# A two-layer block on eight cores: another opening order, gates in three slots, the end finished from PSUM

## The chip, the cores and the metric

The kernel runs as one program on the 8 cores of a Trainium2 chip. Each core takes one of the 8 sequences of the input and computes all of it; the cores exchange nothing, but they run at once and share the chip's memory. The metric is the device time of the slowest core in microseconds (us), median of several runs.

A core has TensorE (PE; PEld is its weight load), VectorE (DVE), ScalarE (ACT), GpSimd (POOL) and the SyncE queue (SP), which here issues every transfer. SBUF is the on-chip memory of 128 partitions, PSUM the memory that PE writes its products to; POOL's instructions here use SBUF only. Each engine takes its instructions strictly in the order in which they were written, and engines wait for one another through counting semaphores.

## The reference

Two layers; in each, `x = x + s * silu(f)`, where `s` is a sequence mixer and `f` a mixture of experts, both of the layer-normalised x:

```
xn = layernorm(x)                                  # x: (8, 512, 256) f32
# layer 0, mixer: 8 kv heads x 2 query heads of 128
q, k, v = xn @ Wq, xn @ Wk, xn @ Wv;  log_g = log_sigmoid(6.906768 + xn @ Wg)
a = (q.k / sqrt(128))**2 * exp(cumsum(log_g)[t] - cumsum(log_g)[s]), causal
s = (a @ v / (sum(a) + 1e-6)) @ Wc + bc
# layer 0, experts: 32 routed (6 chosen from 4 of 8 groups), 2 x 128 shared columns
f = shared + sum_e gate[t, e] * relu(xn @ W1[e].T)**2 @ W2[e].T
# layer 1, mixer: 3-tap convolution + gated cumulative sums
s = conv(xn) + (cumsum((xn @ Wu.T + bu) * gates) * ((xn @ Wv.T + bv) * gates)) @ Wu
# layer 1, experts: 16 routed (4 chosen), 4 x 128 shared columns
f = shared / 5 + 4/5 * sum_e w[t, e] * (silu(xn @ we1[e]) * (xn @ we3[e])) @ we2[e]
```

## The kernel before, in words

A core's x is kept as 256 features (2 chunks of 128 partitions) by 512 tokens. Every large product is made three times, from operands that are split into a high and a low part (`w_hi`, `w_lo`, `xn_hi`, `xn_lo`): hi*hi, hi*lo, lo*hi, the helper `product3` (L94 to L96), one product of 128x512 each. ACT copies the high part (L752 for weights), POOL or DVE subtracts to get the low part (L1418 on POOL, L980 on DVE).

Weights come in pieces through three raw slots and six split slots. SP loads a piece (L349) when the low part of the piece three before it is done.

**Opening.** The tokens also come token-major (`x_tok`, 4 tiles of 128 tokens), in two transfers (L387). DVE takes mean and variance (L987, L991), ACT Ln and Exp (L765, L767), DVE one Newton step on 128x2 numbers (L997 to L1003) and the normalised tokens (L1006). PE warms up with ten dummy products (L437) and transposes the tokens (L445). ACT writes `xn_hi` (L772), DVE `xn_lo` (L1010), and POOL adds the two up again to `xn` (L1469), which the router's products read (L474). Then PE goes through `values` (v for a tile of tokens), `project` (q and k of a head) and the sums of the log gates in an order written out by hand (L676 to L690). The log gates are a chain of small 128x32 operations on DVE (L1057 to L1073), each waiting for the one before; PE needs its end in `decay_sums` (L584, L585), DVE makes running sums of that (L1078 to L1089), and PE spreads them in `turn_g` (L590, L591). From that ACT makes the decays (L803), POOL masks them (L1425 to L1433) and the scores of head 0 are decayed on DVE (L1197). `weigh_high` of head 0 (L535) waits for all eight low parts of v.

**Attention.** Eight heads in an order written by hand; PE is busy without a break there.

**Stage 0, 34 experts.** For expert e PE makes the inner product z (6 products of 128x512), ACT relu (L853), POOL multiplies by the expert's gate row (L1450), DVE by z again (L1249), ACT and DVE split the result (L847, L1234), PE makes the outer product (6 more). z runs three experts ahead. The gate rows lie in DRAM; a pair of experts' rows is broadcast over 128 partitions in one transfer of 512 KB (`load_gates`, L373), into one of two slots of a pair each. SP issues the load of pair n + 1 when the experts of pair n - 1 are gated, in a row with the weight loads.

**After it.** Residual, layer norm, layer 1's mixer (products `mix`), 20 experts of stage 1 with two inner products each, and the end: silu of the sum (L872), times `mixed` (L1263), plus x, for chunk 0 on POOL (L1496), for chunk 1 on DVE (L1288), and two transfers of the output (L428).

## Time and profile before

| | us |
|---|---|
| median of 3 runs (lowest, highest) | 390.67 (388.94, 391.84) |
| the profiled execution | 393.35 |
| its span on the slowest core, core 4 | 391.5 |
| span of cores 0 to 3 | 375.8 to 380.0 |
| span of cores 4 to 7 | 387.1 to 391.5 |
| core 4: PE, DVE, ACT, POOL busy | 363.9, 254.7, 233.3, 202.2 |

The profiled execution is 2.68 us over the median and 1.9 us over its own span. The profile is one execution; every time in it counts from the core's first instruction. A row of the chain or the timeline has start, length, engine, line and operation; in square brackets stands how long the engine was idle before it and what ended that.

### The profile page before, as it was taken

How to read it: one execution, taken by the hardware profiler on the slowest of the kernel's cores; microseconds unless marked ns; L12 is line 12 of the kernel's file. 1: busy time of each engine (PE TensorE's matmuls, PEld its weight loads, DVE VectorE, ACT ScalarE, POOL GpSimd, SP SyncE). 2: the span in 40 equal slices, each digit the busy share in tenths (PEclk: the TensorE clock that was granted, in tenths of full speed). 3: DMA queues.
4: the chain of work that ended last, by engine and by line, in shares of the span. 5: the costliest groups of instructions: out<-in, count | busy, mean ns of one | idle time of the engine just before them, and what ended most of it. 6: DMA issues, size and time to landing. Idle time of an engine off the chain costs nothing.

```text
span 391.5 us, 5216 instructions; the slowest of 8 cores (375.8 to 391.5 us)
## 1 busy us (share of the span) xinstructions
PE 363.9 (93%) x1731; PEld 302.7 (77%) x1731; DVE 254.7 (65%) x454; ACT 233.3 (60%) x429; POOL 202.2 (52%) x188
## 2 busy tenths in 40 slices
PE   5789899999999999999998979998899999999993
PEld 5667788888888898888876758776697787888882
DVE  4485558897797977776664564556569949453444
ACT  3335878978788796665654545555668434445431
POOL 2731747557464665626874375675013437645621
PEclk9999999999999999999999989999999999999999
DMA  6231342212202101348757748875202285777401
GB/s 156 56 118 43 80 73 78 67 37 59 83 28 55 54 2 28 57 115 199 190 151 190 139 148 167 179 186 138 74 3 80 68 218 163 157 185 148 103 0 54
DMA packets 17498, 40.38 MB, mean 103 GB/s; under 512 B 2528, under 2 KB 3264, under 8 KB 17472
## 3 DMA queue, kind: packets, MB, share of 16 engines
q1 hardware_dynamic: 17472, 40.05, 41.5%
q8 instruction: 14, 0.23, 0.2%
q14 instruction: 12, 0.10, 0.1%
HBM read 39.40 MB, written 0.64 MB: 102 GB/s over the span
## 4 chain that ended last, share of the span: by engine, by line
PE 50%; DVE 16%; POOL 10%; issue 8%; DMA 8%; ACT 6%; SPq 1%; POOLq 0%; ACTq 0%; DVEq 0%
PE ring_ps L94 9%; PE ring_ps L96 8%; PE ring_ps L95 8%; POOL scratch L1450 7%; DMA scratch<-gates 4%; POOL w_lo L1418 3%; PE acc_ps L536 2%; PE one_ps L560 2%; PE one_ps L544 2%; PE acc_ps L553 2%; PE one_ps L94 2%; PE acc_ps L535 2%; DMA w_raw<-in_w_e 2%; PE acc_ps L94 2%; PE one_ps L96 2%
## 5 line engine op out<-in xcount | busy, mean ns | idle before, releaser
L1450 POOL TENSOR_TENSOR scratch<-scratch 128x512 f32<-128x512 f32 x48 | 64.7, 1348 | 72.8 <-DMA scratch<-gates 36.8
L94 PE MATMUL ring_ps<-xn_hi,w_hi 128*128 128x512 f32 (+1 forms) x208 | 82.5, 397 | 6.1 <-POOL w_lo L1418 4.8
L1418 POOL TENSOR_TENSOR w_lo<-w_raw,w_hi 128x512 fp32r<-128x512 f32 (+1 forms) x42 | 65.8, 1571 | 36.5 <-ACT w_hi L752 36.4
L95 PE MATMUL ring_ps<-xn_lo,w_hi 128*128 128x512 f32 (+1 forms) x208 | 80.5, 387 | 0.0
L96 PE MATMUL ring_ps<-xn_hi,w_lo 128*128 128x512 f32 (+1 forms) x208 | 80.4, 387 | 0.0
L1439 POOL TENSOR_TENSOR a_lo<-scratch,a_hi 128x512 fp32r<-128x512 f32 (+2 forms) x48 | 55.6, 1175 | 30.9 <-ACT scratch L823 30.9
L94 PEld LDWEIGHTS ring_ps<-xn_hi,w_hi 128*128 128x128 f32 x208 | 39.3, 189 | 16.3 <-issue 8.1
L752 ACT ACTIVATE w_hi<-w_raw 128x512 fp32r<-128x512 f32 (+1 forms) x69 | 48.8, 710 | 4.9 <-DMA w_raw<-in_w_e 4.5
L847 ACT ACTIVATE a_hi<-ring_ps 128x512 fp32r<-128x512 f32 x34 | 20.4, 599 | 44.4 <-DVE ring_ps L1249 43.5
L96 PEld LDWEIGHTS ring_ps<-xn_hi,w_lo 128*128 128x128 f32 x208 | 39.2, 189 | 8.3
L94 PE MATMUL acc_ps<-a_hi,w_hi 128*128 128x512 f32 x108 | 43.2, 400 | 2.5 <-DVE a_lo L1234 2.5
L95 PEld LDWEIGHTS ring_ps<-xn_lo,w_hi 128*128 128x128 f32 x208 | 39.3, 189 | 6.7
L95 PE MATMUL acc_ps<-a_lo,w_hi 128*128 128x512 f32 x108 | 42.6, 394 | 0.0
L96 PE MATMUL acc_ps<-a_hi,w_lo 128*128 128x512 f32 x108 | 42.6, 394 | 0.0
L1249 DVE TENSOR_TENSOR ring_ps<-scratch,ring_ps 128x512 f32<-128x512 f32 x32 | 22.2, 694 | 30.2 <-POOL scratch L1450 30.0
L1197 DVE TENSOR_TENSOR ring_ps<-ring_ps,scratch 128x512 f32<-128x512 f32 (+2 forms) x48 | 28.2, 603 | 19.6 <-PE ring_ps L96 18.1
L853 ACT ACTIVATE scratch<-ring_ps 128x512 f32<-128x512 f32 x54 | 32.0, 592 | 10.7 <-PE ring_ps L96 10.5
L1234 DVE TENSOR_TENSOR a_lo<-ring_ps,a_hi 128x512 fp32r<-128x512 f32 x34 | 23.4, 689 | 11.8 <-ACT a_hi L847 10.9
L847 ACT ACTIVATE a_hi<-scratch 128x512 fp32r<-128x512 f32 x20 | 12.6, 632 | 30.8 <-DVE scratch L1249 26.3
L821 ACT ACTIVATE a_hi<-ring_ps 128x512 fp32r<-128x512 f32 (+2 forms) x48 | 25.5, 530 | 7.9 <-DVE ring_ps L1197 7.3
L1249 DVE TENSOR_TENSOR scratch<-scratch,ring_ps 128x512 f32<-128x512 f32 x16 | 11.0, 685 | 25.9 <-POOL scratch L1450 25.9
L94 PEld LDWEIGHTS acc_ps<-a_hi,w_hi 128*128 128x128 f32 x108 | 20.4, 189 | 9.2 <-DVE a_lo L1234 5.1
(223 smaller groups left out, 734.5 us busy)
## 6 DMA issues: line engine op xcount, KB each, us to landing
scratch<-gates SPq DMA_DIRECT2D x24, 512.0 KB, 6.3
w_raw<-in_w_e SPq DMA_DIRECT2D x34, 256.0 KB, 4.2
w_raw<-in_w_e SPq DMA_DIRECT2D x20, 384.0 KB, 4.0
w_raw<-in_w_qk SPq DMA_DIRECT2D x8, 384.0 KB, 5.7
wc_raw<-in_w_c SPq DMA_DIRECT2D x8, 256.0 KB, 3.0
scratch<-g_rows SPq DMA_DIRECT2D x7, 256.0 KB, 5.2
w_raw<-in_w_v SPq DMA_DIRECT2D x4, 256.0 KB, 4.4
w_raw<-in_w_mix SPq DMA_DIRECT2D x3, 256.0 KB, 3.9
```

Of the source, the lines that this page charges most:

```text
L94: pe.matmul(out, w_hi, x_hi, start=first, stop=False)
L95: pe.matmul(out, w_hi, x_lo, start=False, stop=False)
L96: return pe.matmul(out, w_lo, x_hi, start=False, stop=last)
L752: act.activation(w_hi[:, p % W_SLOTS, 0:width], w_raw[:, p % RAW_SLOTS, 0:width], ACT.Copy).then_inc(w_hi_ready, 1)
L821: act.activation(a_hi[:, there], score, ACT.Square, scale=DH ** -0.5).then_inc(a_hi_ready, 1)
L847: act.activation(h_slot(a_hi, e), h_plain(ex, e), ACT.Copy).then_inc(ex.h_hi_ready, 1)
L853: act.activation(e_act[:, e % E_SLOTS], ex.z_bank(e), ACT.Silu if ex.stage else ACT.Relu).then_inc(ex.act_ready, 1)
L1197: dve.tensor_tensor(score, score, decay[:, h % 2, at:at + width], ALU.mult).then_inc(decayed, 1)
L1249: dve.tensor_tensor(h_out, act_in, z_in, ALU.mult).then_inc(ex.h_ready, 1)
L1418: pool.tensor_tensor(w_lo[:, p % W_SLOTS, 0:width], w_raw[:, p % RAW_SLOTS, 0:width], w_hi[:, p % W_SLOTS, 0:width].bitcast(F32), ALU.subt ...
L1439: pool.tensor_tensor(a_lo[:, at:at + width], att[:, at:at + width], a_hi[:, at:at + width].bitcast(F32), ALU.subtract).then_inc(a_ready, 1)
L1450: pool.tensor_tensor(act_io, act_io, ex.e_gate[:, r % 4], ALU.mult).then_inc(ex.gated, 1)
```

## The change

Five edits in one kernel:

- **Tokens.** `x_tok` comes in four transfers of one tile each, instead of two. Eleven dummy products instead of ten, and two and three more of them after the transposes of tiles 1 and 3.
- **PSUM operands.** `dev` (the first guess of the deviation) and `q2` (the square in the log gates' series) lie in PSUM instead of SBUF. The Newton step has three operations instead of four. ACT copies `xn` from the transposed tokens in PSUM; POOL's two additions go.
- **Order.** PE: the third projection of head 0 and the fourth tile of `values` before `decay_sums`, and the first tile of part 1 before `turn_g`. DVE: the chain of the log gates is cut into four pieces with splits in between, and two more splits come ahead of the running sums. `weigh_high` of head 0 waits for seven of the eight low parts, the last being waited for by its second query head.
- **Gates.** Stage 0 has three slots of gate pairs (stage 1 keeps two). Two pairs are loaded when the last decay is applied; the third slot lies over buffers of the attention, so a wait for the last division stands ahead of it.
- **End.** In stage 1 silu and the product with `mixed` for chunk 1 stay in PSUM, the last addition is made in halves, and chunk 1 leaves in two transfers.

```diff
-WARM_UP, WARM_NORM = 10, 14
+WARM_UP, WARM_TURN, WARM_NORM = 11, (0, 2, 0, 3), 14
...
+G_SLOTS = (3, 2)
...
-        z, absz, u, den, ratio, q2, poly, logg = dec[0:8]
+        z, absz, u, den, ratio, poly, logg = dec[0:7]
+        q2 = acc_ps[:, 0, 0:small]
...
-        dev, dev_fix = (scratch[:, LN_NEWT + n * TT:LN_NEWT + (n + 1) * TT] for n in (2, 3))
+        dev, dev_fix = acc_ps[:, :, 0:TT // 2], scratch[:, LN_NEWT + 2 * TT:LN_NEWT + 3 * TT]
...
-        e_gate0, e_gate1 = area(2 * E_SLOTS * T, 4, T), area(MIX_SUM, 4, T)
+        e_gate0, e_gate1 = area(2 * E_SLOTS * T, 2 * G_SLOTS[0], T), area(MIX_SUM, 2 * G_SLOTS[1], T)
...
-                after(sp, ex.gated, 2 * (n - 1))
-                slot = n % 2
+                after(sp, ex.gated, 2 * (n + 1 - ex.pairs))
+                slot = n % ex.pairs
...
-                    if r is not None and r % 2 == 0 and r + 2 < ex.n_routed:
-                        load_gates(ex, r // 2 + 1)
+                    if r is not None and r % 2 == 0 and r + 2 * ex.pairs - 2 < ex.n_routed:
+                        load_gates(ex, r // 2 + ex.pairs - 1)
                     if nxt < len(PIECES):
                         load_w(nxt)
 
-            for n in range(HALVES):
-                tiles = slice(n * TT // 2, (n + 1) * TT // 2)
-                sp.dma_start(x_tok[:, tiles], a["x_tok"].rearrange("(t p) d -> p t d", p=P)[:, tiles]).then_inc(tok_loaded[n], 16)
+            for t in range(TT):
+                sp.dma_start(x_tok[:, t], a["x_tok"][t * P:(t + 1) * P, :]).then_inc(tok_loaded[t], 16)
...
             sp.wait_ge(decayed, QH * NTILE)
             load_gates(ex0, 0)
+            load_gates(ex0, 1)
+            sp.wait_ge(fixed, 3 * QH)
...
-            for k in range(KC):
-                sp.wait_ge(x_out[k], 1)
-                sp.dma_start(out[:, k], x[:, k]).then_inc(out_stored, 16)
-            sp.wait_ge(out_stored, 16 * KC)
+            sp.wait_ge(x_out[0], 1)
+            sp.dma_start(out[:, 0], x[:, 0]).then_inc(out_stored, 16)
+            for n in range(HALVES):
+                sp.wait_ge(x_out[1], n + 1)
+                sp.dma_start(out[:, 1, half(n)], x[:, 1, half(n)]).then_inc(out_stored, 16)
+            sp.wait_ge(out_stored, 16 * (1 + HALVES))
...
                     mm.then_inc(tok_turned, 1)
+                    keep_warm(WARM_TURN[t], ring_ps[:, 3])
...
                 if i == 0:
+                    pe.wait_ge(v_ready, 2 * TT - 1)
+                    pe.wait_ge(g_t_ready, 1)
+                if i == 1:
                     pe.wait_ge(v_ready, 2 * TT)
...
-            decay_sums()
             project(0, 2)
             values(0, [3])
+            decay_sums()
+            values(1, [0])
...
-                    act.activation(dev[:, there], moments[:, there, 1], ACT.Ln, bias=eps_ln[:, :]).then_inc(tok_ln, 1)
+                    act.activation(dev[:, n], moments[:, there, 1], ACT.Ln, bias=eps_ln[:, :]).then_inc(tok_ln, 1)
                     act.wait_ge(tok_ln, n + 1)
-                    act.activation(dev[:, there], dev[:, there], ACT.Exp, scale=-0.5).then_inc(tok_dev, 1)
+                    act.activation(dev[:, n], dev[:, n], ACT.Exp, scale=-0.5).then_inc(tok_dev, 1)
...
+                for n in range(HALVES):
+                    act.wait_ge(xn_ready, n + 1)
+                    act.activation(xn[:, :, half(n)], turned(n), ACT.Copy).then_inc(normed, 1)
...
-                        act.activation(silu[:, k, tok], acc_ps[:, k, tok], ACT.Silu).then_inc(silu_ready, 1)
+                        act.activation((acc_ps if ex.stage else silu)[:, k, tok], acc_ps[:, k, tok], ACT.Silu).then_inc(silu_ready, 1)
...
-                    d, f, v = dev[:, there], dev_fix[:, there], moments[:, there, 1]
+                    d, f, v = dev[:, n], dev_fix[:, there], moments[:, there, 1]
...
-                    dve.wait_ge(tok_newton, 4 * n + 1)
-                    dve.tensor_tensor(f, f, d, ALU.mult).then_inc(tok_newton, 1)
-                    dve.wait_ge(tok_newton, 4 * n + 2)
-                    dve.scalar_tensor_tensor(out=f, in0=f, scalar=-3.0, in1=d, op0=ALU.add, op1=ALU.mult).then_inc(tok_newton, 1)
-                    dve.wait_ge(tok_newton, 4 * n + 3)
-                    dve.tensor_scalar(f, f, -0.5, None, ALU.mult).then_inc(tok_newton, 1)
-                    dve.wait_ge(tok_newton, 4 * n + 4)
+                    dve.wait_ge(tok_newton, 3 * n + 1)
+                    dve.scalar_tensor_tensor(out=f, in0=f, scalar=-0.5, in1=d, op0=ALU.mult, op1=ALU.mult).then_inc(tok_newton, 1)
+                    dve.wait_ge(tok_newton, 3 * n + 2)
+                    dve.scalar_tensor_tensor(out=f, in0=f, scalar=1.5, in1=d, op0=ALU.add, op1=ALU.mult).then_inc(tok_newton, 1)
+                    dve.wait_ge(tok_newton, 3 * n + 3)
...
-            def log_gates():
+            def log_gates_ratio():
...
-                for odd in (15, 13, 11, 9, 7, 5, 3):
+
+            def log_gates_series(odds):
+                for odd in odds:
                     link(dve.scalar_tensor_tensor(out=poly[:, :], in0=poly[:, :], scalar=1.0 / odd, in1=q2[:, :], op0=ALU.add, op1=ALU.mult))
+
+            def log_gates_last():
...
-                    gain(k, slice(0, T), HALVES + 1 + k + 1)
-                last = KC - 1
+                    dve.wait_ge(silu_ready, HALVES + 1 + k + 1)
+                    dve.tensor_tensor(acc_ps[:, k] if k == last else mixed[:, k], mixed[:, k], acc_ps[:, k], ALU.mult).then_inc(gained, 1)
                 dve.wait_ge(gained, HALVES + 1 + KC)
-                dve.tensor_tensor(x[:, last], x[:, last], mixed[:, last], ALU.add).then_inc(x_out[last], 1)
+                for tok in (half(0), half(1)):
+                    dve.tensor_tensor(x[:, last, tok], x[:, last, tok], acc_ps[:, last, tok], ALU.add).then_inc(x_out[last], 1)
...
-            log_gates()
+            log_gates_ratio()
             v_low(0, [1])
+            log_gates_series((15, 13, 11))
             qk_low(0, 0)
+            log_gates_series((9, 7, 5, 3))
             qk_low(0, 1)
-            sum_gates()
+            log_gates_last()
             v_low(0, [2])
             qk_low(0, 2)
+            sum_gates()
             v_low(0, [3])
+            v_low(1, [0])
             copy_g()
-            v_low(1, [0])
...
-            for n in range(HALVES):
-                pool.wait_ge(xn_ready, n + 1)
-                pool.tensor_tensor(xn[:, :, half(n)], xn_hi[:, :, half(n)].bitcast(F32), xn_lo[:, :, half(n)].bitcast(F32),
-                                   ALU.add).then_inc(normed, 1)```

Three places of the order that each engine gets. A row has the line (of its own kernel), the operation with output and inputs, the size, and what it waits for; row numbers are left out.

DVE in the opening, from the logits (`scratch` holds the log gates' numbers) to the copy of the sums, before:

```order
L1064 TENSOR_SCALAR scratch<-scratch 128x32 [waits dec_u_ready]
L1065 RECIPROCAL scratch<-scratch 128x32 [waits dec_steps]
L1066 TENSOR_TENSOR scratch<-scratch 128x32 [waits dec_steps]
L1067 TENSOR_TENSOR scratch<-scratch 128x32 [waits dec_steps]
L1068 TENSOR_SCALAR scratch<-scratch 128x32 [waits dec_steps]
L1070 SCALAR_TENSOR_TENSOR scratch<-scratch 128x32 [waits dec_steps] x7
L1071 SCALAR_TENSOR_TENSOR scratch<-scratch 128x32 [waits dec_steps]
L1072 TENSOR_SCALAR scratch<-scratch 128x32 [waits dec_steps]
L1073 SCALAR_TENSOR_TENSOR scratch<-scratch 128x32 [waits dec_steps]
L1099 TENSOR_TENSOR v_lo<-ring_ps,v_hi 128x512 [waits v_hi_ready]
L1187 TENSOR_TENSOR qk_lo<-ring_ps,qk_hi 128x512 [waits qk_hi_ready] x2
L1078 MEMSET scratch 128x32
```

and now, from the square on:

```order
L1077 TENSOR_TENSOR acc_ps<-scratch 128x32 [waits dec_steps]
L1078 TENSOR_SCALAR scratch<-acc_ps 128x32 [waits dec_steps]
L1113 TENSOR_TENSOR v_lo<-ring_ps,v_hi 128x512 [waits v_hi_ready,dec_steps]
L1082 SCALAR_TENSOR_TENSOR scratch<-scratch,acc_ps 128x32
L1082 SCALAR_TENSOR_TENSOR scratch<-scratch,acc_ps 128x32 [waits dec_steps] x2
L1201 TENSOR_TENSOR qk_lo<-ring_ps,qk_hi 128x512 [waits qk_hi_ready,dec_steps]
L1082 SCALAR_TENSOR_TENSOR scratch<-scratch,acc_ps 128x32
L1082 SCALAR_TENSOR_TENSOR scratch<-scratch,acc_ps 128x32 [waits dec_steps] x3
L1201 TENSOR_TENSOR qk_lo<-ring_ps,qk_hi 128x512 [waits qk_hi_ready,dec_steps]
L1085 SCALAR_TENSOR_TENSOR scratch<-scratch 128x32
L1086 TENSOR_SCALAR scratch<-scratch 128x32 [waits dec_steps]
L1087 SCALAR_TENSOR_TENSOR scratch<-scratch 128x32 [waits dec_steps]
```

Three splits of 128x512 that stood behind the chain stand inside it, and the seven operations of the series read one operand from PSUM.

PE at the sums of the log gates (L94 to L96 before and L95 to L97 now are `product3`; `ring_ps<-w_hi` is `values`, `ring_ps<-xn_hi` is `project`), before:

```order
L584 MATMUL one_ps<-scratch,upto 128x32 [waits logg_ready]
L585 MATMUL one_ps<-scratch,ones 128x32
L94 MATMUL ring_ps<-xn_hi,w_hi 128x512 [waits qk_ready]
...
L94 MATMUL ring_ps<-w_hi,xn_hi 128x512 [waits w_lo_pool,v_ready,xn_ready]
...
L590 MATMUL one_ps<-ident,scratch 128x128 [waits g_ready]
L591 MATMUL one_ps<-scratch,ones 128x512
L94 MATMUL acc_ps<-w_hi,xn_hi 128x512 [waits w_lo_pool,log_out,xn_ready]
```

and now:

```order
L95 MATMUL ring_ps<-xn_hi,w_hi 128x512 [waits qk_ready]
...
L95 MATMUL ring_ps<-w_hi,xn_hi 128x512 [waits w_lo_pool,v_ready,xn_ready]
...
L593 MATMUL one_ps<-scratch,upto 128x32 [waits logg_ready]
L594 MATMUL one_ps<-scratch,ones 128x32
L95 MATMUL acc_ps<-w_hi,xn_hi 128x512 [waits w_lo_pool,log_out,xn_ready]
...
L599 MATMUL one_ps<-ident,scratch 128x128 [waits g_ready]
L600 MATMUL one_ps<-scratch,ones 128x512
```

Twelve products of 128x512 (a projection and a tile of values, six each) moved ahead of the sums; between sums and spreading there are six now instead of twelve.

SP at the start of stage 0, before:

```order
L373 DMA scratch<-gates 128x1024 [waits decayed]
L349 DMA w_raw<-in_w_e 128x512 [waits w_lo_dve]
L373 DMA scratch<-gates 128x1024
L349 DMA w_raw<-in_w_e 128x512 [waits w_lo_pool]
L349 DMA w_raw<-in_w_e 128x512 [waits w_lo_dve]
L373 DMA scratch<-gates 128x1024 [waits gated_e0]
```

and now:

```order
L376 DMA scratch<-gates 128x1024 [waits decayed]
L376 DMA scratch<-gates 128x1024
L352 DMA w_raw<-in_w_e 128x512 [waits w_lo_dve,fixed]
L376 DMA scratch<-gates 128x1024
L352 DMA w_raw<-in_w_e 128x512 [waits w_lo_pool]
L352 DMA w_raw<-in_w_e 128x512 [waits w_lo_dve]
L376 DMA scratch<-gates 128x1024 [waits gated_e0]
```

One load of a pair more stands at the start; from there on the loads alternate as before, each for one pair later.

## Rows read from the trace of the kernel before

**Rows 1.** Spans and mean granted clock, slowest cores and the two dies.

```profile
core 4: 391.5 us, clock 0.994
core 5: 391.2 us, clock 0.982
...
die 0 (median of its cores): 377.5 us, clock 0.986
die 1 (median of its cores): 390.2 us, clock 0.984
```

**Rows 2.** The page's slices: PE busy tenths, 9.8 us each, core 4.

```profile
PE   5789899999999999999998979998899999999993
```

**Rows 3.** Busy time by stretch (length, engines, clock, DMA share, GB/s), core 4, from stage 0.

```profile
174.10:276.20 102.10, 94.42 (x399) 75.06 (x399) 59.10 (x87) 54.84 (x100) 63.67 (x49) 0.98 0.69 166
276.20:391.50 115.30, 106.52 (x498) 86.68 (x497) 68.70 (x113) 56.02 (x86) 46.69 (x29) 0.99 0.41 103
```

**Rows 4.** The same two stretches on core 1.

```profile
172.10:262.40 90.30, 90.30 (x399) 74.62 (x398) 58.12 (x87) 58.05 (x101) 64.04 (x49) 1.00 0.62 187
262.40:375.80 113.40, 105.48 (x498) 86.92 (x496) 67.61 (x113) 56.59 (x86) 46.33 (x29) 0.99 0.34 104
```

**Rows 5.** Waits of core 4: us in total, times, longest us.

```profile
POOL scratch L1450 <- DMA scratch<-gates: 36.8, 15, 5.9
ACT w_hi L752 <- DMA w_raw<-in_w_e: 4.5, 1, 4.5
```

**Rows 6.** Gate loads (L373) from issue to landing in stage 0, core 4.

```profile
DMA to landing us min/median/max: 3.9/5.9/8.1
```

**Rows 7.** Weight loads (L349) from issue to landing in stage 0, core 4.

```profile
DMA to landing us min/median/max: 2.5/4.0/7.8
```

**Rows 8.** Timeline of SP in stage 0, core 1.

```profile
193.79 0.43 SPq L373 DMA_DIRECT2D scratch<-gates  x1
...
199.43 0.43 SPq L373 DMA_DIRECT2D scratch<-gates  x1
```

**Rows 9.** Timeline of POOL in stage 0, core 1.

```profile
199.21 1.29 POOL L1450 TENSOR_TENSOR scratch<-scratch 128x512 f32<-128x512 f32 x1 [1.50 <-DMA scratch<-gates]
```

**Rows 10.** Timeline of DVE in the opening, core 5.

```profile
6.14 0.13 DVE L997 SCALAR_TENSOR_TENSOR scratch<-scratch 128x2 f32<-128x2 f32 x1
6.30 0.16 DVE L999 TENSOR_TENSOR scratch<-scratch 128x2 f32<-128x2 f32 x1
...
7.55 1.23 DVE L997 SCALAR_TENSOR_TENSOR scratch<-scratch 128x2 f32<-128x2 f32 x1
...
8.81 1.19 DVE L999 TENSOR_TENSOR scratch<-scratch 128x2 f32<-128x2 f32 x1
...
19.59 4.13 DVE L1070 SCALAR_TENSOR_TENSOR scratch<-scratch 128x32 f32<-128x32 f32 x7
```

**Rows 11.** Timeline of POOL in the opening, core 5.

```profile
7.40 2.58 POOL L1418 TENSOR_TENSOR w_lo<-w_raw,w_hi 128x512 fp32r<-128x512 f32 x2 [5.18 <-ACT w_hi L752]
```

**Rows 12.** Timeline of PE in the opening, core 5.

```profile
24.44 0.41 PE L584 MATMUL one_ps<-scratch,upto 128*128 128x32 f32 x2 [2.07 <-DVE scratch L1073]
```

**Rows 13.** A stretch behind that gap, core 5 (columns as in the stretches above).

```profile
26.00:28.00 2.00, 2.00 (x6) 1.54 (x6) 1.74 (x9) 0.00 (x0) 0.00 (x0) 0.50 0.00 0
```

**Rows 14.** Timeline of PE up to the first head, core 4.

```profile
2.26 4.64 PE L437 MATMUL one_ps<-upto 128*128 128x128 f32 x20 [2.26 <-POOL upto L1463]
...
13.12 0.79 PE L94 MATMUL ring_ps<-w_hi,xn_hi 128*128 128x512 f32 x1
...
19.68 0.63 PE L95 MATMUL ring_ps<-w_lo,xn_hi 128*128 128x512 f32 x1
...
21.95 0.39 PE L95 MATMUL ring_ps<-xn_lo,w_hi 128*128 128x512 f32 x1
...
44.67 0.50 PE L535 MATMUL acc_ps<-a_hi,v_hi 128*128 128x512 f32 x1 [1.54 <-DVE v_lo L1099]
```

**Rows 15.** Timeline at the end, core 4.

```profile
386.54 1.63 DVE L1288 TENSOR_TENSOR x<-x,xn 128x512 f32<-128x512 f32 x1
```

23 lines of the change are left out of this document (11 added, 12 removed).

## The prediction

> **What bounds the kernel.** I read the spans of all cores first. The cores of die 1 take 12.7 us longer than those of die 0, at the same mean clock [rows 1]; the time of the kernel is the time of die 1, so the first question is where that difference arises. The page's slices [rows 2] (9.8 us each) say that PE is busy in nine tenths or more nearly everywhere; the exceptions are the first three slices and the fifth, slices 22 and 24 (206 to 235 us, in stage 0), 28 and 29 (264 to 284 us) and the last. Then I cut the span at two events, the first gating of stage 0 and the first silu behind it. Stage 0 takes 102.10 us on core 4 and 90.30 us on core 1, where PE is busy all 90.30 [rows 3, 4]; the rest behind it takes 115.3 against 113.4. So 11.8 us are lost in stage 0 on the slow die, and nobody can be faster there than 90.3 without taking products out. The waits name the cause: POOL waits 36.8 us for gate rows, 15 times, up to 5.9 us, while ACT waits for weights once [rows 5]. A gate load takes 5.9 us in the median and 8.1 at most on core 4 [rows 6]. On core 1 the load issued at 193.79 has to be there when POOL could go on, and POOL starts at 199.21 after 1.50 us of waiting [rows 8, 9]: its lead is 199.21 - 1.50 - 193.79 = 3.9 us, so even the fast die lives at the edge, and the slow die is beyond it.
>
> The opening is the second place. Up to the first head, PE waits for DVE and runs part of its products at half clock: on core 4 products of 128x512 last 0.63 us at 19.68 and 0.39 at 21.95 [rows 14], the levels of 1.2 and 2.4 GHz. From the sixth slice to stage 0 PE is at nine tenths or more in every slice, so a microsecond saved in the opening arrives at stage 0 whole.
>
> **The gates (stage 0).** SP issues a load at the same event as before, when the pair before the running one is gated, but for one pair later. The lead grows by one pair of experts, 2 x 90.30 / 34 = 5.3 us, from 3.9 to 9.2 us; that is above the longest landing of 8.1 [rows 6]. The first wait goes too, as two pairs are loaded while the attention ends. The added wait for the last division stands on SP ahead of the weight load that waits for a low part anyway; behind it are weights of pieces that PE needs three experts later. I cost it at nothing; if it came last it would cost one late weight load, at most some 2 us once. Late next are the weights: median 4.0, maximum 7.8 us [rows 7]. They keep their lead, and a longer landing now meets experts that go by every 2.7 instead of 3.0 us. z runs three experts ahead, 8 us of PE's work, which hides a single late piece. Bytes: core 4 moved 166 GB/s x 102.1 us = 16.9 MB; in 90.3 us that is 188 GB/s, which core 1 moved at a DMA share of 0.62, and which would be 0.69 x 188/166 = 0.78 for core 4 [rows 3, 4]. No bound, but fuller than before. Between the ends of 90.3 (all waits go) and 102.1 (they turn into weight waits) I take 92.5, near the fast die: 9.6 us saved.
>
> **The opening.** (a) *PSUM operands.* On core 5 the first Newton step's two operations take 0.13 and 0.16 us, the same two for the second half 1.23 and 1.19 [rows 10], and they do so exactly while POOL makes two low parts from 7.40 to 9.98 [rows 11]. The series of seven takes 4.13 us, 0.59 each, partly beside POOL. With an operand in PSUM I expect the short times: 2.1 us less for the step. The Trainium skill (SBUF — State Buffer, section SBUF: two separate sides) says that DVE with two SBUF inputs and GpSimd share a port pair that one of them locks for a whole instruction. The trace agrees: 1.23 against 0.13. By that rule the two normalising operations behind it, which have a single tensor input, can be held in a two-port mode as well, and then most of the 2.1 is merely passed on to them. I take the cautious half, 1 us, for the normalised tokens. (b) *Dummies.* Ten take 4.64 us [rows 14], 0.46 each at half clock. The three behind the last transposes stand straight ahead of the first product: up to 1.4 us, of which some falls into the wait for `xn_lo`. Net of (a): 0.5 us saved, between 1.5 saved and 1 lost. (c) *Four token transfers.* Same bytes; two more issues on SP push the first weights back by 2 x 0.43 us (an issue's length, rows 8), while the queue is full anyway: 0, at most 0.9 lost. The Trainium skill (DMA: Bandwidth & Descriptors, section Bandwidth) speaks against this edit: it advises batches of a megabyte and more and gives smaller ones a worse rate. By it the last tile would land later than the second half did. (d) *xn on ACT instead of POOL.* Two copies of 128x512 beside PE's first products; ACT is in time for the router, POOL gains two operations: 0. (e) *Clock.* From 13.12 to some 21.7 us core 4's products ran at half level: 8.6 us that would be 4.3 at full level. The dummies fill the gaps that lay between warm-up, transposes and products. Ends: 0 (the clock stays down as long) and 4.3; I take 3, since PE is now busy almost without a break from 2.26 us on. (f) *Order.* On core 5 PE stood 2.07 us for the end of the log gates [rows 12] and then ran at half level again: 0.50 in 26 to 28 us [rows 13]. Twelve products, 2.7 us at 0.23, now come in between, so the gap of 2.07 goes; its half-clock stretch (1 us lost in those 2 us alone) goes with it. The core that has this loss (5) hasn't all of (e), so per core it is one or the other: 3. Next late: only six products, 1.4 us, lie between the sums and the spreading, and DVE must fit its running sums in there: a new gap of 0 to 2 us, taken as 1. (g) *weigh_high with seven parts:* the 1.54 us for the last low part of v on core 4 [rows 14] goes; `decays` starts without a tile of v ahead of it. I take 1.5, ends 0 and 1.54. Sum of the opening: 0.5 + 3 - 1 + 1.5 = 4 us, and 1 more for one product group that no longer follows the spreading on ACT's way to the decays: 5 us, between 0 and 9.
>
> **The end.** DVE's last addition takes 1.63 us beside POOL [rows 15]; with an operand in PSUM it is free of POOL, and the last transfer is half as big, but a third issue of 0.43 comes. Between 0 and 1.0; I take 0.4.
>
> **Sum.** 9.6 + 5 + 0.4 = 15 us off the profiled execution of 393.35: 378.4. The median stands 2.7 below that execution. If the difference was in the gate waits it vanishes with them, if not it stays; with about two thirds of it, 376.5. Span 375 for the slowest core, the dies 0 to 3 us apart.
>
> **Rivals.**
> *Opening only.* On die 1 the weights take the gates' place: POOL's waits go, ACT's for `w_raw` come, and PE loses the same. For it: 7.8 us maximum landing, DMA share to 0.78. Against: one single ACT wait now. Stage 0 stays near 102: 378.4 + 9.6 - 2.7 = 385.3. The Trainium skill (HBM Reference, section Latency) names an access of 0.2 us on average that becomes 2 us under high load. By it a landing of 8.1 could become 9.9, above the lead of 9.2, and a part of this case would come true. The chance, from the rows alone: 0.15.
> *Gates only.* The clock stays low in the opening or falls in the new gap ahead of the spreading; what (a) and (g) give, the dummies and the gap eat. 376.5 + 5 = 381.5. For it: the half-clock stretch behind a gap of 2.07 on core 5, and that the new gap has the same cause. 0.15.
> *Nothing of both.* If the 36.8 us of gate waits were covered by z running ahead, and the slow die had another reason: 390. Against it stand the PE column of rows 3 and 4. That the edit doesn't do what it says is excluded for the gates by SP's order. 0.05.
> *Slower.* Place: stage 0 on die 1. With a pair more in flight each transfer slows, so that the core moves less in sum. From under 16.9 MB / 107.5 us = 157 GB/s on, against 166 now, it eats the other gains of 5.4; at 150 GB/s stage 0 takes 112.7, the sum is 10.6 - 5.4 = 5.2 worse: 396. The traffic per expert is the same and core 1 moves 187, so 0.03.
> *Forecast,* 376.5, its own range 372 to 381: 0.60. Better still (all ends on the good side), 370: 0.02.
>
> **Numbers.** A measurement of this kernel tells 1%, 3.9 us, from no change; under 386.8 is faster. Forecast, gates only, the better case and four fifths of opening only give 0.89 faster; nothing and the rest of opening only 0.08; slower 0.03. The range leaves out slower, nothing, half of opening only and the forecast's best edge: 371.5 to 384.
>
> **What would show it.** Stage 0 on core 4: PE busy equal to its length within 2 us, POOL's waits for gates under 5 us; ACT waits for `w_raw` if *opening only* is right. In the opening: the Newton step's operations at 0.2 us or less each, no wait of PE for `logg` over 0.5 us, no granted clock of 0.50 between the first product and 30 us; a gap ahead of the spreading around 1 us, and if it is over 2 us, *gates only*. The wait ahead of head 0's first `weigh_high` gone. The forecast is wrong if die 1 stays 8 us or more behind die 0.

## The result: 375.89 us, 15.4 us faster

| | before | after |
|---|---|---|
| median of six runs each (lowest, highest), us | 391.25 (388.94, 425.65) | 375.89 (375.17, 378.98) |
| ratio, 95% interval | | 0.9649 (0.959 to 0.9709) |
| profiled execution, us | 393.35 | 376.14 |
| span of cores 0 to 3 | 375.8 to 380.0 | 370.6 to 374.4 |
| span of cores 4 to 7 | 387.1 to 391.5 | 368.8 to 372.8 |
| start of stage 0, mean of the 8 cores (range) | 173.7 (171.2 to 175.0) | 166.9 (165.4 to 168.4) |
| stage 0 | 90.3 to 102.4 | 90.24 to 90.30 |
| from the first silu to the end | 113.4 to 115.3 | 113.1 to 116.0 |

The changed kernel was run six times more beside the later variants (experiment 9): 377.51 (376.71 to 380.56), where the kernel before had a median of 390.21 over 13 runs. The comparisons leave out executions that are long for their kernel, and an execution called disturbed below is one in which some cores had a mean granted clock of 0.80 to 0.92. The kernel before is often long for a reason of its own (experiment 2 says why), so its ratios differ from chip to chip; below I compare variants with the changed kernel, in us. Its two measurements, 375.89 and 377.51, are 1.6 apart. A difference of that size between two kernels is not shown by their times alone; where I go on from one, it is by their profiles.

Spans and granted clocks after, which answer to [rows 1]:

```profile
core 1: 374.4 us, clock 0.995
...
core 4: 372.0 us, clock 0.998
...
die 0 (median of its cores): 373.3 us, clock 0.995
die 1 (median of its cores): 371.1 us, clock 0.998
```

The slow die is gone, and a core of the other die now ends last. The slices of PE on core 1, 9.4 us each, which answer to [rows 2]:

```profile
PE   5899989999999999999999999999898989999994
```

The two holes in stage 0 are gone. Of the dips at slices 29, 31 and 33 only the last is new, a gap of 1.10 us that comes up again below; the gaps of 0.54 to 0.58 us in the other two stood in the kernel before as well. Core 4 by stretch: opening from its first product at 11.68 on, attention, stage 0, rest ([rows 3] has the last two of before; columns as there):

```profile
11.68:26.29 14.61, 13.90 (x73) 11.24 (x71) 11.38 (x35) 8.44 (x16) 6.22 (x4) 1.00 0.34 100
26.29:166.47 140.18, 138.16 (x740) 120.72 (x740) 106.93 (x200) 110.25 (x222) 79.05 (x89) 1.00 0.24 63
166.47:256.72 90.25, 90.25 (x399) 74.62 (x398) 57.57 (x87) 57.63 (x101) 63.96 (x49) 1.00 0.72 182
256.72:371.96 115.24, 106.29 (x498) 86.69 (x496) 68.86 (x114) 55.89 (x86) 46.63 (x29) 0.99 0.33 103
```

PE is busy all 90.25 us of stage 0. Its waits for transfers, against [rows 5]:

```profile
ACT w_hi L761 <- DMA w_raw<-in_w_e: 6.2, 3, 5.1
POOL scratch L1469 <- DMA scratch<-gates: 4.6, 1, 4.6
```

Fifteen waits for gate rows became one, and that one is in stage 1. Gate loads and weight loads of stage 0 on core 4, from issue to landing ([rows 6, 7] before):

```profile
DMA to landing us min/median/max: 4.8/5.8/7.4
...
DMA to landing us min/median/max: 2.6/4.0/6.2
```

They land as late as before (median 5.8 against 5.9). What changed is how early they are asked for.

In the opening, DVE on core 4:

```profile
6.41 0.12 DVE L1009 SCALAR_TENSOR_TENSOR scratch<-scratch,acc_ps 128x2 f32<-128x2 f32 x1
...
6.96 0.73 DVE L1016 TENSOR_SCALAR scratch<-scratch 128x256 f32<-128x256 f32 x2
7.61 0.15 DVE L1009 SCALAR_TENSOR_TENSOR scratch<-scratch,acc_ps 128x2 f32<-128x2 f32 x1
7.79 0.16 DVE L1011 SCALAR_TENSOR_TENSOR scratch<-scratch,acc_ps 128x2 f32<-128x2 f32 x1
...
8.18 2.58 DVE L1016 TENSOR_SCALAR scratch<-scratch 128x256 f32<-128x256 f32 x2
```

and POOL beside it:

```profile
8.07 2.54 POOL L1437 TENSOR_TENSOR w_lo<-w_raw,w_hi 128x512 fp32r<-128x512 f32 x2 [5.86 <-ACT w_hi L761]
```

The Newton operations that took 1.23 and 1.19 beside POOL [rows 10, 11] take 0.15 and 0.16. But the two normalising operations behind them, 0.73 when POOL is idle, now take 2.58.

PE at the sums and the spreading, core 4, against [rows 12]:

```profile
23.64 0.31 PE L593 MATMUL one_ps<-scratch,upto 128*128 128x32 f32 x2
...
26.12 0.33 PE L599 MATMUL one_ps<-ident,scratch 128*128 128x128 f32 x1 [0.51 <-DVE neg_g L1103]
```

No gap ahead of the sums, and a new one of 0.5 ahead of the spreading. And a place where time was lost, most of it on die 0: the chain of waits of core 2 between the stages (start, length, what), and PE behind it (five cores have such a gap, 0.46 to 1.85 us, where the kernel before has none):

```profile
290.56 2.73 DMA gates<-g_t
293.30 7.56 DMA scratch<-gates
```

```profile
303.05 0.50 PE L95 MATMUL ring_ps<-xn_hi,w_hi 128*128 128x512 f32 x1 [1.85 <-DVE scratch L1263]
```

### The profile page after: what moved, and what is told of

It reads as the page before. It is cut to its first block, busy times and chain, and to the rows that moved or that the text cites. A ratio compares the mean times of both kernels' runs of the same rounds, so it can differ in the third digit from the quotient of the medians.

```text
span 374.4 us, 5247 instructions; the slowest of 8 cores (368.8 to 374.4 us)
## 1 busy us (share of the span) xinstructions
PE 357.1 (95%) x1743; PEld 300.5 (80%) x1743; DVE 250.1 (67%) x453; ACT 236.9 (63%) x431; POOL 199.6 (53%) x186
## 2 busy tenths in 40 slices
PE   5899989999999999999999999999898989999994
## 4 chain that ended last, share of the span: by engine, by line
PE 74%; DVE 10%; ACT 6%; DMA 6%; issue 2%; POOL 1%; SPq 1%; DVEq 0%; ACTq 0%; POOLq 0%
PE ring_ps L95 13%; PE ring_ps L97 12%; PE ring_ps L96 12%; PE acc_ps L95 6%; PE acc_ps L96 6%; PE acc_ps L97 6%; PE one_ps L95 2%; PE acc_ps L545 2%; DMA w_raw<-in_w_e 2%; PE one_ps L569 2%; PE one_ps L553 2%; PE acc_ps L562 2%; PE acc_ps L544 2%; PE one_ps L97 2%; PE one_ps L96 2%; DMA scratch<-g_rows 2%
## 5 line engine op out<-in xcount | busy, mean ns | idle before, releaser
L1469 POOL TENSOR_TENSOR scratch<-scratch 128x512 f32<-128x512 f32 x48 | 64.4, 1342 | 62.0 <-ACT scratch L865 57.0
L1437 POOL TENSOR_TENSOR w_lo<-w_raw,w_hi 128x512 fp32r<-128x512 f32 (+1 forms) x42 | 65.6, 1565 | 38.0 <-ACT w_hi L761 37.1
L95 PE MATMUL ring_ps<-xn_hi,w_hi 128*128 128x512 f32 (+1 forms) x208 | 82.1, 395 | 1.4 <-DVE scratch L1263 1.1
L761 ACT ACTIVATE w_hi<-w_raw 128x512 fp32r<-128x512 f32 (+1 forms) x69 | 49.2, 714 | 18.0 <-DMA w_raw<-in_w_e 10.5
L95 PEld LDWEIGHTS ring_ps<-xn_hi,w_hi 128*128 128x128 f32 x208 | 39.1, 188 | 9.8 <-DVE scratch L1263 2.0
L95 PE MATMUL acc_ps<-a_hi,w_hi 128*128 128x512 f32 x108 | 42.4, 393 | 0.4 <-DVE a_lo L1248 0.4
L1263 DVE TENSOR_TENSOR scratch<-scratch,ring_ps 128x512 f32<-128x512 f32 x16 | 11.0, 686 | 27.8 <-POOL scratch L1469 27.8
L1263 DVE TENSOR_TENSOR ring_ps<-scratch,ring_ps 128x512 f32<-128x512 f32 x32 | 22.2, 695 | 9.5 <-POOL scratch L1469 9.5
L835 ACT ACTIVATE scratch<-ring_ps 128x512 f32<-128x512 f32 (+2 forms) x48 | 25.7, 536 | 0.0
L95 PEld LDWEIGHTS acc_ps<-a_hi,w_hi 128*128 128x128 f32 x108 | 20.3, 188 | 5.9 <-DVE a_lo L1248 1.8
```

Source lines behind the costliest of these rows:

```text
L95: pe.matmul(out, w_hi, x_hi, start=first, stop=False)
L761: act.activation(w_hi[:, p % W_SLOTS, 0:width], w_raw[:, p % RAW_SLOTS, 0:width], ACT.Copy).then_inc(w_hi_ready, 1)
L835: act.activation(att[:, there], score, ACT.Square, scale=DH ** -0.5).then_inc(squared, 1)
L1263: dve.tensor_tensor(h_out, act_in, z_in, ALU.mult).then_inc(ex.h_ready, 1)
L1437: pool.tensor_tensor(w_lo[:, p % W_SLOTS, 0:width], w_raw[:, p % RAW_SLOTS, 0:width], w_hi[:, p % W_SLOTS, 0:width].bitcast(F32), ALU.subt ...
L1469: pool.tensor_tensor(act_io, act_io, ex.e_gate[:, r % (2 * ex.pairs)], ALU.mult).then_inc(ex.gated, 1)
```

## The experiments

Four kernels (experiments 1 to 4) ran on a first chip, the other eight on a second. "Changed kernel" is the one of this document; 377.51 is its time on the second chip, and on which chip it had 375.89 isn't known. Every profile is one execution.

**1. The gates alone, on the kernel before.**

```diff
+G_SLOTS = (3, 2)
...
+            load_gates(ex0, 1)
+            sp.wait_ge(fixed, 3 * QH)
```

> The kernel before with the gate slots alone (three pairs in stage 0, two pairs loaded while the attention ends, the wait for the last division); opening and end as before. Theory (the sum's own term): a lead of one pair more covers every landing, so stage 0 takes 90.3 to 92.5 us on all eight cores, the dies end within 3 us of each other, and the time is that of the changed kernel plus what opening and end gave: 6.8 us (mean start of stage 0 in the two profiles, 173.7 against 166.9) and 0.3 at the end, so 383 (381 to 385). Rival: the gates' part is worth less alone, because the shared memory is asked for at another moment: stage 0 stays over 95 us on die 1 and the time over 386.

380.74 us (380.29 to 381.60, four runs), 0.3 under the expected range. Stage 0 takes 90.24 to 90.27 us on seven cores and 91.09 on core 4:

```profile
173.00:264.09 91.09, 90.89 (x399) 74.40 (x398) 60.95 (x87) 55.17 (x101) 63.49 (x49) 1.00 0.78 180
```

The gates bring about 10.5 us of the 15.4 (12.1 if counted from the 392.86 of the kernel before beside this run), opening and end together 4.9.

Two neighbouring cores, 4 and 5, are slow here too. Their gate loads land after 7.4 and 7.7 us in the median and after 8.8 and 9.2 at most, their weight loads after up to 8.6, and on core 4 ACT waits for weights, most of it in stage 0:

```profile
ACT w_hi L756 <- DMA w_raw<-in_w_e: 20.2, 10, 4.7
```

PE loses 0.8 us by that on core 4 and nothing on core 5. So the third slot doesn't make the loads faster; it makes a slow pair of cores nearly free. The wait for weights that the rival *opening only* named does come, but costs 0.8 us instead of 9.6.

**2. The changed kernel with two slots in stage 0.**

```diff
-G_SLOTS = (3, 2)
+G_SLOTS = (2, 2)
...
-            load_gates(ex0, 1)
-            sp.wait_ge(fixed, 3 * QH)
```

> The changed kernel with two gate slots in stage 0 again, and so without the second early load and without the wait for the last division. Theory: stage 0 is bound by gate rows again on the cores of one die, 99 to 102 us there against 90.3, POOL waits 30 us and more for gate rows; time 376 + 9 to 12 = 385 to 388. Rival: with the earlier opening the cores reach stage 0 closer together or the slow die was an accident of that one profile: then both dies take 92 or less and the time stays under 380.

Both answers came out. The four runs gave 378.04, 379.56, 387.58 and 390.29. The profile is of the second: stage 0 takes 90.3 to 93.8 us, with POOL waiting 13 to 27 us in sum, mostly hidden by z running ahead:

```profile
POOL scratch L1467 <- DMA scratch<-gates: 26.9, 11, 3.9
```

In the run of 390.29, cores 2 and 3 took 388.5 and 387.7 and the others 370.6 to 380.2. The kernel before does the same. In six of its 13 executions beside the last experiments no core is over 385 (382.15 to 386.77 us). In five of the others neighbours 0 and 1, 2 and 3, 4 and 5 or 6 and 7 are long together, by 8 to 15 us in the mean of the two, and the last two are disturbed. An example of the five: 388.6 and 391.0 on cores 0 and 1 with all others at 381.3 or less. So what is slow is a **pair of cores**, and another pair from one execution to the next. In the profile before two pairs happened to lie on one die. Of the 33 undisturbed executions of the kernel before beside the experiments 24 have a core over 385 us; of the 59 of kernels with three slots none has (379.8 at most). The Trainium skill (HBM Reference, section Specifications (TRN2)) says that two cores share one memory domain and its bandwidth; that cores are slow by twos agrees, though no run here changed what the neighbour asks for.

**3. Without the five dummies of the opening.**

```diff
-WARM_UP, WARM_TURN, WARM_NORM = 11, (0, 2, 0, 3), 14
+WARM_UP, WARM_TURN, WARM_NORM = 11, (0, 0, 0, 0), 14
```

> The changed kernel without the five dummy products behind the transposes of tiles 1 and 3; all else the same. Theory (the dummies hold the clock): the granted clock falls to 0.50 for 3 to 7 us between 8 and 25 us on most cores, as it did in the kernel before, and the time is 1.5 to 3.5 us longer (377.5 to 379.5). Rival (they stand in the way): the first product starts up to 0.8 us earlier, the clock is as in the changed kernel, and the time is 0 to 0.8 shorter. Second rival: the clock is granted by where the window of the chip falls, as likely with as without them, and the time is within 0.5 us.

377.43 us (377.09 to 379.38): 1.5 more than 375.89, at the lower end of the first theory, but no more than 377.51, so the times don't decide. The clocks speak for the theory without settling it: in all six executions the core that ends last has a mean clock of 0.977 to 0.984; in the changed kernel that is so in five of twelve, and in five of the six of experiment 7, whose opening is the same. Core 5 of the profile:

```profile
9.40:23.10 13.70, 12.67 (x39) 10.22 (x40) 6.62 (x17) 5.27 (x10) 5.80 (x5) 0.50 0.47 125
```

Its clock stays at half level for 13.7 us after gaps of 1.24, 1.11 and 0.58 us around the transposes. From the first product to the spreading the granted clock is 0.71 to 0.76 on four cores, where the changed kernel has 0.89 to 1.00 on all eight. Stage 0 starts at 169.1 in the mean against 166.9 (168.1 in experiment 9). This run had a second effect, which experiment 7 takes up.

**4. With the old end.**

> The changed kernel with the end of the kernel before (silu and product of chunk 1 in SBUF, one addition, one transfer). In the profiles the time from the last product's end to the end of the span is 5.38 to 5.45 us in the changed kernel and 5.64 to 5.72 on six cores, 6.33 on cores 4 and 5 in the kernel before. Theory: the end is worth 0.3 us, at most 0.9; time 376.1 to 376.8, within what a measurement tells from none. Rival: nothing, because the third issue on SP eats it: the same tail of 5.4.

376.57 us (375.94 to 379.23) against 375.89: no difference that the runs can tell. In the profile the time behind PE's last product is 5.62 to 5.66 us on seven cores and 5.90 on one, against 5.38 to 5.45. The end is worth 0.2 to 0.3.

**5. With the old order of PE and DVE** (the places are those shown in the change).

> The changed kernel with the order of the kernel before, on PE (decay_sums ahead of the third projection and the fourth tile of values, the first tile of part 1 behind turn_g) and on DVE (the chain of the log gates in one piece, the split of that tile behind the copy of the sums); PSUM operands, dummies, gates and end stay. Theory (the order takes the 1.8 to 2.9 us gap of PE at the sums away and so holds the clock, and moves one group of six products from behind the spreading to ahead of it): a gap of 1 to 2.5 us at the sums again, on cores where it comes a granted clock of 0.50 for 3 to 7 us behind it, the way from the spreading to stage 0 back from 140.2 to 143.3 or 141.7 us; time 3 to 4.5 us longer, 379 to 380.5. Rival: the PSUM operands make the chain short enough by themselves (seven steps of about 0.2 us are 1.4 instead of 4.1): no gap over 0.5, time at most 1 us longer.

378.73 us (378.51 to 378.76) against 377.51 for the changed kernel on this chip: 1.2 more, under the 3 to 4.5 of the theory and over the rival's 1 by little. The changed kernel's own executions reach from 376.71 to 380.56 there, so I go by the profile. A gap of 0.43 to 1.92 us is back ahead of the sums on seven cores. The clock fell behind it on two of them, after gaps of 1.85 and 0.87 us, and not on core 0, after 1.92. Core 1:

```profile
24.00:27.00 3.00, 3.00 (x9) 2.33 (x8) 2.52 (x7) 0.60 (x1) 0.00 (x0) 0.50 0.01 3
```

So both are partly right: the short series makes the gap smaller (2.0 to 2.9 us on six cores before), the order removes it (in experiment 9 one core still has 1.04). The way from the spreading to stage 0 is 142.05 us, between 143.3 before and 140.2 after; 1.4 of the 1.85 is the length of the six products that moved.

**6. The operands back in SBUF** (`dev` and `q2`; the three Newton operations and `xn` on ACT stay).

> The changed kernel with the first guess of the deviation and the square of the log gates' series in SBUF again (three Newton operations as in the changed kernel). Theory (port): operations of DVE on two SBUF operands that fall beside POOL's low parts take 1.2 us instead of 0.15: the first product starts 1 to 2 us later on cores where they meet, and the series takes 2 us more, which the new order hides; time 0.5 to 2 us longer. Rival: the first product waits for the tokens' transfers and the transposes, and the Newton step is hidden in that: the first product starts where it does now (10.6 to 12.4 us) and the time is within 0.5 us.

Three of its four runs gave 378.50, 378.50 and 379.37 (a disturbed one 420.22), 1.0 more than the changed kernel in the median, which the times alone don't show. Core 0:

```profile
8.74 1.14 DVE L1010 SCALAR_TENSOR_TENSOR scratch<-scratch 128x2 f32<-128x2 f32 x1
9.92 1.18 DVE L1012 SCALAR_TENSOR_TENSOR scratch<-scratch 128x2 f32<-128x2 f32 x1
11.14 0.73 DVE L1015 TENSOR_SCALAR scratch<-scratch 128x256 f32<-128x256 f32 x2
```

On cores 0 and 7 both waits are on the Newton step again, and the pair behind is free of them. On the other six it is one of each kind or the pair alone: the pair takes 1.6 to 2.6 us. The first product comes at 13.0 us in the mean against 12.2 in experiment 9, stage 0 starts at 170.0 against 168.1. On four cores PE waits 1.38 us for a low part behind the longer series. Six cores have a stretch of half clock, 3.4 or 6.8 us.

**7. Five dummies fewer behind the layer norm, far from the opening.**

```diff
-WARM_UP, WARM_TURN, WARM_NORM = 11, (0, 2, 0, 3), 14
+WARM_UP, WARM_TURN, WARM_NORM = 11, (0, 2, 0, 3), 9
```

> The changed kernel with nine instead of fourteen dummy products behind the layer norm between the stages. In the kernel without the five dummies of the opening the write of stage 1's gate rows lands in 1.48 us (from the last issue to the issue of the load behind it) on all eight cores; in the changed kernel it takes 2.74 to 3.26 on all eight, and there one 16 KB packet of the instruction queue q8 starts 1.4 to 2.4 us after the first write, against 2.4 us and more after it there. Theory (position of the instruction fetch): five products fewer ahead of that place, wherever they are taken out, shift the fetch by about 1.1 us to later; the write lands in 1.5 us again on all cores, stage 1's first gate rows come 1.3 to 1.8 us earlier, and the way from the last silu of stage 0 to the end goes from 113.1 to 116.0 to 113.1 to 114.5; time 0.5 to 1.5 us shorter, 374.5 to 375.5. Rival (another cause, for instance what the opening's dummies do to the bank they write, or when the cores meet): the write still takes 2.7 or more, time the same. Risk: the clock falls behind the layer norm with fewer dummies; then a granted clock of 0.50 stands there and the time is longer.

In the changed kernel one of the four small writes of the gate rows lands late. On core 2, landings of those writes, and the transfers between the first issue and the load behind them:

```profile
DMA to landing us min/median/max: 1.4/1.5/2.7
```

```profile
q1 hardware_dynamic: 128, 0.03, 3.9%
q8 instruction: 1, 0.02, 1.7%
```

With five products fewer ahead of the place, on the same core:

```profile
DMA to landing us min/median/max: 1.4/1.5/1.5
```

```profile
q1 hardware_dynamic: 128, 0.03, 5.3%
```

No instruction packet lies between them, and the write takes 1.48 to 1.50 us on all eight cores. The four writes are 64 packets of 512 bytes. In five of the 14 profiles (the kernel before among them) the last of these has started 2.4 us after the first issue, the packet of q8 starts at 2.5 us or later or not near it at all, and the step takes 1.46 to 1.50 us, on every core. In the other nine the packet of q8 starts at 1.6 to 3.5 us, and the step takes 2.5 to 3.9 us, on every core. When the packet starts doesn't separate the two by itself (2.5 to 3.5 us occurs in both), but what follows it does: on all 72 cores of the nine profiles the last two or three packets of the write start only when the packet of q8 has ended, within 0.13 us. From the last packet to the next issue 1.1 to 1.3 us pass then, instead of 0.4, which stays open. From the silu to the end it takes 113.2 to 114.5 us now, as expected. The time is not shorter, though: 377.58 (375.48 to 378.79) against 377.51, where 374.5 to 375.5 was expected. In five of the six runs one core has a mean clock of about 0.98, and that core ends last; in the profile it is core 0, with 13.7 us of half clock from 10.7 us on. That the write is held while the packet is under way is shown; the 1 us it costs doesn't show in the time, and that the clock of the opening hides it is my reading.

**8. Stage 1's first gate pair in two transfers.**

```diff
+                    for half_pair, done in ((0, ex.g_first), (1, ex.g_loaded[0])):
+                        sp.dma_start(ex.e_gate[:, half_pair:half_pair + 1],
+                                     ex.gates[half_pair:half_pair + 1, :].unsqueeze(0).to_broadcast([P, 1, T])).then_inc(done, 16)
```

> The changed kernel with the first pair of gate rows of stage 1 loaded as two transfers of one row each (256 KB over 128 partitions), the first gating waiting for the first alone. In the changed kernel that pair lands 4.65 to 7.6 us after its issue, POOL waits 2.5 to 5.4 us for it and PE 0 to 1.85 us behind that. Theory (the landing is the bytes' time and the row is on the path): the first row lands in 3 to 4.5 us, PE's gap at the first outer product of stage 1 goes, the way from the last silu of stage 0 to the end is 113.1 to 113.5 on all cores; time 0.5 to 2 us shorter. Rival: the landing is mostly latency and the three weight loads issued behind it: 0 to 0.5 shorter, or longer by the additional issue of 0.4 us ahead of those weights.

Three runs gave 376.06, 379.74 and 380.07 (a disturbed one 415.12). The first row lands after 3.5 to 6.0 us where the pair took 4.6 to 7.6, and nothing is gained: PE now has gaps of 0.8 to 1.8 us behind a low part on five cores. The chain of core 3:

```profile
295.07 9.63 DMA w_raw<-in_w_e
304.72 0.85 ACT w_hi L767
305.60 0.96 DVE w_lo L998
```

Now the weights issued behind it are last. My theory fell here. That the burst of 512 KB of gate rows and three pieces of 384 KB bounds that place, whatever their order, is my reading of it; no run made the burst smaller.

**9. The changed kernel again.**

> The changed kernel once more, unaltered, as the measure for the three beside it and for the earlier runs of variants that were made on another chip. Expected: 375 to 379 us as in its six runs so far. If it stands at 375.5 to 376.5, the variants that stood at 377.4 to 378.9 on the second chip really cost 1.5 to 3 us; if it stands at 377 to 378, part of that is the chip and the moment.

377.51. Of the 1.7 to 3 us by which the variants of experiments 5 to 7 stood over 375.89, 1.6 was the chip or the moment; which of the two isn't told apart.

**10. The normalising operations also with an operand in PSUM.**

```diff
-                    dve.scalar_tensor_tensor(out=f, in0=f, scalar=1.5, in1=d, op0=ALU.add, op1=ALU.mult).then_inc(tok_newton, 1)
+                    dve.scalar_tensor_tensor(out=d, in0=f, scalar=1.5, in1=d, op0=ALU.add, op1=ALU.mult).then_inc(tok_newton, 1)
...
-                        dve.tensor_scalar(norm_tok[:, t], x_tok[:, t], moments[:, t, 0:1], dev_fix[:, t:t + 1],
-                                          ALU.subtract, ALU.mult).then_inc(tok_normed, 1)
+                        dve.scalar_tensor_tensor(out=norm_tok[:, t], in0=x_tok[:, t], scalar=moments[:, t, 0:1],
+                                                 in1=d[:, t % 2:t % 2 + 1].to_broadcast([P, D]),
+                                                 op0=ALU.subtract, op1=ALU.mult).then_inc(tok_normed, 1)
```

> The changed kernel in which the deviation's last Newton step is written to PSUM and the four normalising operations read it there as a tensor operand (broadcast over 256 features), so that they too have one operand of two outside SBUF. In the changed kernel the pair of them for the second half takes 2.1 to 2.65 us on six cores, beside POOL's two low parts of 2.54, and 1.17 and 1.52 on the two cores where POOL was in between; the first pair takes 0.73. Theory (what the Newton step no longer waits for is passed on to the next operation that needs the port): the second pair takes about 1 us on all cores, the way from the first Newton operation to the first product goes from 5.3 us on six cores to 3.9 to 4.5, and stage 0 starts 1 us earlier; time 0.5 to 1.3 us shorter than the changed kernel beside it. Rival (the pair waits for something else, or an operation on a tensor operand is itself as slow): the pair stays over 2 us, or takes over 1.5 on all cores, and the first product is no earlier.

375.59 (374.64 to 377.55), 1.9 less than experiment 9, and more than the 0.5 to 1.3 expected. Stage 0 starts 1.2 us earlier in the mean (166.9 against 168.1); and in none of the six executions has the core that ends last a mean clock of 0.984 or less, as in three of the six of experiment 9, which may be chance. DVE and POOL on core 4:

```profile
9.39 0.87 DVE L1016 SCALAR_TENSOR_TENSOR scratch<-scratch,acc_ps 128x256 f32<-128x256 f32 x2
```

```profile
8.66 2.51 POOL L1438 TENSOR_TENSOR w_lo<-w_raw,w_hi 128x512 fp32r<-128x512 f32 x2 [6.44 <-ACT w_hi L761]
```

0.87 on all eight cores, with POOL working right beside. The way from the first Newton operation to the first product is 3.7 to 4.8 us, against 4.2 to 5.6 in experiment 9. The edit changes the kind of operation as well as where its operand lies; the runs don't tell these two apart.

**11. That, and the dummies set anew** (12, (0, 2, 0, 4), 7).

> The kernel with the normalising operations of the one before, and the dummies set anew: twelve at the start, two and four behind the transposes, seven (not fourteen) behind the layer norm, so that the instruction fetch comes as late as in the run with nine there. Theory: the write of stage 1's gate rows lands in 1.48 us on all cores (a gain of 0 to 1.5 us for the slowest core), the gap of 0.83 ahead of the first product is filled to 0.6, the first product comes 1 us earlier: 1 to 2.5 us shorter than the changed kernel beside it. Rival: which core meets a stretch of half clock in the opening decides the slowest core, and that is as frequent as before: within 0.5 us.

**374.05** (373.49 to 374.65): 3.5 us, 0.9%, less than the changed kernel beside it, and 1.5 less than experiment 10. That is more than the theory's 2.5, and this is the narrowest spread of the kernels with six executions. One core of eight has a stretch of half clock, and the write takes 1.47 to 1.49 on all. What the dummies gave and what the write gave isn't told apart. What is left between the cores is again the landing of stage 1's first gate rows: on core 0

```profile
289.67 1.46 DMA gates<-g_t
291.15 7.84 DMA scratch<-gates
```

**12. Two token transfers.**

> The changed kernel with the tokens in two transfers of two tiles again. In the kernel before DVE begins with both tiles of a half at once, in the changed one it takes up the first tile at 3.05 to 3.3 us and then waits 0.2 to 1.7 us for the next ones (transfers land 2.1 to 4.1 us after their issue). Theory as the sum had it (same bytes): the first Newton step begins within 0.3 us of where it did, time within 0.5 us of the changed kernel beside it. Rival (a smaller transfer lands less well; the fourth lands later than the second half did): the first product comes 0.3 to 1 us earlier with two, time 0.3 to 1 shorter. Rival the other way: two more issues ahead of the weights were what let them land; time 0.5 longer.

Times of 374.80, 379.19 and 379.37 (and 416.96, disturbed) don't decide. The profiles do for the step: the first Newton operation starts at 6.2 us in the median of the cores, against 7.1 in experiment 9, and the first product at 10.9 against 12.3. DVE of core 3 with two transfers, then with four:

```profile
3.98 0.75 DVE L1000 BATCH_NORM_STATS2 scratch<-scratch 128x6 f32<-128x256 f32 x2 [3.98 <-DMA scratch<-in_x_tok]
...
5.09 0.75 DVE L1000 BATCH_NORM_STATS2 scratch<-scratch 128x6 f32<-128x256 f32 x2
```

```profile
3.06 0.79 DVE L999 BATCH_NORM_STATS2 scratch<-scratch 128x6 f32<-128x256 f32 x2 [3.06 <-DMA scratch<-in_x_tok]
...
5.29 0.43 DVE L999 BATCH_NORM_STATS2 scratch<-scratch 128x6 f32<-128x256 f32 x1 [1.23 <-DMA scratch<-in_x_tok]
6.31 0.43 DVE L999 BATCH_NORM_STATS2 scratch<-scratch 128x6 f32<-128x256 f32 x1 [0.59 <-DMA scratch<-in_x_tok]
```

With four, the first tile comes 0.9 us earlier and the last over 1 us later, and it is the last that counts. SP of the same core, two and four:

```profile
0.81 0.94 SPq L390 DMA_DIRECT2D scratch<-in_x_tok  x2
```

```profile
0.81 1.79 SPq L389 DMA_DIRECT2D scratch<-in_x_tok  x4
```

Most of it is the issues. The last of four starts at 2.17 us and the last of two at 1.29, 0.88 later; from issue to landing the last takes 4.4 us in the median of the cores against 3.8, another 0.5. This part of the change costs about a microsecond at the first product. Two transfers together with experiment 11 were not tried.

## Why the prediction was right, point by point

The forecast was 376.5 and the time is 375.89; the profiled execution lost 17.2 us where the sum said 15 (core 4 itself lost 19.5, and core 1 ends last now). That the forecast is met within 0.6 us is partly luck: gates and opening gave more than their terms, and a loss behind stage 0 that stood in no term took some of it back. By the times the gates gave 10.5 and opening and end 4.9 (experiment 1), against 9.6 and 5.4.

- **Gates: 9.6 predicted, 11.8 measured on core 4.** Stage 0 went to its floor instead of 92.5. The argument by the lead (3.9 to 9.2 us against a longest landing of 8.1) was right, with less room than it seems: a landing of 9.2 occurs in experiment 1, on a core of a slow pair. Of the 2.2 allowed for late weights 0.8 was needed on one core there and none in the changed kernel; that the longest landing of weights fell from 7.8 to 6.2 on core 4 says little, as core 4 was in a slow pair before and wasn't after (core 0 has 7.9). The wait for the last division cost nothing that a row shows. What I read wrongly was where the slowness sits: not in a die, but in whichever pair of cores is hit. The forecast survived, since the remedy is the same; a reader of one profile can't see it.
- **Opening: 5 predicted, 6.8 measured in the mean, 7.7 on core 4.** The failed step is in (e) and (f), "per core it is one or the other". I had looked at cores 4 and 5. Six cores had a gap of 2.0 to 2.9 us at the sums, with 3.4 to 6.8 us of half clock behind it, and half clock between 8 and 20 us in most cases too. Both went: the mean granted clock from the first product to the spreading rose on core 1 from 0.82 to 0.89 and on five cores to 1.00. (Core 4 before has no record of its clock until 21.6 us; there the half level shows in its products of 0.63 us [rows 14].) The forecast that no clock of 0.50 would be left held on five cores; three kept 3.4 us.
- **(a) PSUM operands.** 2.1 us off the Newton step was right. Of it 1.4 to 1.9 came back in the normalising pair (2.1 to 2.65 us on six cores instead of 0.73), more than the half I had given it, and the first product came only 0.35 us earlier in the mean (11.65 against 12.00), with the loss of (c) in it. The Trainium skill (SBUF — State Buffer, section SBUF: two separate sides) has the rule: an operation of DVE with two SBUF inputs, or in a two-port mode, and one of GpSimd take the shared pair of ports in turn, each for its whole instruction. The trace agrees at both places: 1.23 became 0.15, and operations of 0.41 took up to 1.38 beside POOL. Experiment 10 shows the rest of the way: 2.58 became 0.87.
- **(b) Dummies.** The net with the clock is right in sign: without them stage 0 starts 1.0 to 2.2 us later (169.1 against 168.1 and 166.9). The size isn't shown by the times (experiment 3).
- **(c) Token transfers.** Costed at 0, at most 0.9; the missed step. With four, the Newton step begins 0.9 us later and the first product 1.4 later in one pair of profiles. I had charged the two more issues of 0.43 us to the weights alone, but they stand ahead of the last tile too, and make 0.88 of the 1.4 us by which it lands later (experiment 12). The Trainium skill's advice for large batches (DMA: Bandwidth & Descriptors, section Bandwidth), which I cited against this edit and left out of the sum, pointed the right way here. The rate of the smaller transfers is at most the other 0.5, though: one of 128 KB landed after 2.9 us in the median on core 3, one of 256 KB after 3.4.
- **Gap ahead of the spreading.** 1 us predicted, 0.5 measured on seven cores and 1.0 on one.
- **(g) Seven low parts.** From the spreading to stage 0 it went from 143.3 to 140.2 us. The order explains 1.85 of it (experiment 5). The rest, 1.2 to 1.3, fits the profiles: the wait of 1.54 us [rows 14] is gone from all eight cores, and a new one of 0.3 stands ahead of a projection a little earlier. It was not run by itself. Nor was `xn` on ACT.
- **After stage 0.** I costed it at nothing, and cores 0 to 3 lost 0.4 to 2.6 us there, core 7 1.4. A part is the write that meets an instruction packet (1.3 to 1.8 us later, experiment 7), a part the landing of the first pair (up to 7.6 us).
- **End.** 0.4 predicted, 0.2 to 0.3 measured, 0.9 on core 4, where DVE's addition had stood beside POOL.
